# Scatters one batch later, token turn one block later, and a new form of the expert's second product

### What does this kernel compute?

```python
h = _L0_tok_ref(x, channel_weights); h = jnp.concatenate([h, txt], axis=1)     # 64 x 228 x 192
h = h + _L0_attn_ref(_layernorm(h), ...)                                       # 12 heads of 16, causal, with sinks
# feed-forward part on xf = _layernorm(h), N = 64 * 228 tokens, E = 8, H = 512, D = 192
top_p, top_i = jax.lax.top_k(jax.nn.softmax(xf @ gate_w.T), 2)
cap = ceil(1.25 * 2 * N / E)
buf = zeros((E * cap + 1, D)).at[safe].set(x_rep)          # each expert's rows, in order of arrival
z = 2.0 * buf
z = z * rsqrt(mean(z * z, -1) + 1e-6) * norm_w[:, None, :]
g, u = split(einsum('ecd,ehd->ech', z, w13), 2, -1)
y = buf + einsum('ech,edh->ecd', silu(g) * u, w2)
out = (cw[:, None] * y_tok).reshape(N, 2, D).sum(axis=1)   # weighted, back to the tokens
return h + out
```

### What was edited?

In pass 1 GpSimd's step now ends with the scatters of the batch five back (`gone`) and one further scatter follows the loop; TensorE turns `xn` after score block C2, and makes the first half of q and k after `attend(pe, t, 0)`. In the expert part the hidden values and the second weights are each split into a rounded fp32r part and the fp32r rest, and the second product is three fp32r products for each fp32 one; ScalarE makes the rounded part, VectorE the rest. Next weights are prepared in six pieces in the last two tiles of an expert. GpSimd's adds wait for earlier adds only at the first tile of an expert, rows with numbers past the tokens are dropped and not written, and `take_numbers` runs behind `weigh_rows`.

```diff
@@ step_tensor
-            ring("S1 C1 S2")
+            ring("S1 C1 S2 C2")
             if a:
                 turn_xn(pe, a)
-            ring("C2 S3")
+            ring("S3")
+            if t:
+                attend(pe, t, 0)
             if a:
                 make_qk(pe, a, 0)
-            if t:
-                attend(pe, t, 0)
@@ pass1_gpsimd
+                gone = Batch(half, par, 5) if known is None or 0 <= known - 5 < B else None
...
-                if z:
-                    scatter_waits(pool, z, fill)
+                if gone:
+                    scatter_waits(pool, gone, fill)
...
+            scatter_waits(pool, Batch((B - 1) // 2, (B - 1) % 2), None)
@@ make_hid, and the two that are new
         def make_hid(dve, n, j):
             dve.wait_ge(silued, 4 * n + j + 1)
+            nc.vector.tensor_tensor(hid[:, j, :], bank[2 * (j % 2) + 1][:, 0:ROWS], act_g[:, j % 2, :], ALU.mult).then_inc(hid_made, 1)
+
+        def high_hid(act, n, j):
+            act.wait_ge(hid_made, 4 * n + j + 1)
             if j == 0:
-                wait(dve, down, n)
...
+                wait(act, down, n)
+            nc.scalar.activation(hid2[:, j, 0, :], hid[:, j, :], ACT.Copy).then_inc(hid_high, 1)
+
+        def low_hid(dve, n, j):
+            dve.wait_ge(hid_high, 4 * n + j + 1)
+            nc.vector.tensor_tensor(hid2[:, j, 1, :], hid[:, j, :], hid2[:, j, 0, :].bitcast(fp32),
+                                    ALU.subtract).then_inc(hid_low, 1)
@@ expert_down
-                pe.wait_ge(hid_made[j], n + 1)
+                pe.wait_ge(hid_low, 4 * n + j + 1)
                 for s in range(SUB):
-                    ins = nc.tensor.matmul(bank[6 + s // 2][0:TT, D * (s % 2):D * (s % 2 + 1)], hid[:, j, TT * s:TT * (s + 1)],
-                                           w_dn[e_par][:, j, :], start=(j == 0 and s % 2 == 0), stop=(j == 3),
-                                           skip_group_check=True)
+                    dst = bank[6 + s // 2][0:TT, D * (s % 2):D * (s % 2 + 1)]
+                    at = slice(TT * s, TT * (s + 1))
+                    for part, (h_part, w_part) in enumerate(((0, 0), (0, 1), (1, 0))):
+                        ins = nc.tensor.matmul(dst, hid2[:, j, h_part, at], w_dn2[e_par][:, j, w_part, :],
+                                               start=(j == 0 and s % 2 == 0 and part == 0), stop=(j == 3 and part == 2),
+                                               skip_group_check=True)
@@ add_rows
-            pool.wait_ge(y_weighted, n + 1)
             pool.wait_ge(numbered, n + 1)
-            if par:
-                hold(pool, added[0], 16 * SUB * (pair + 1), held)
-            else:
-                hold(pool, added[1], 16 * SUB * pair, held)
+            if first:
+                wait(pool, added[0], 16 * SUB * pair)
+                wait(pool, added[1], 16 * SUB * pair)
+            hold(pool, y_weighted, n + 1, held)
...
-                    in_=ys[par][:, s, :], in_offset=None, bounds_check=TOKENS + ROWS - 1, oob_is_err=True,
+                    in_=ys[par][:, s, :], in_offset=None, bounds_check=TOKENS - 1, oob_is_err=False,
@@ one tile of VectorE
                 make_hid(dve, n, 0)
                 make_z(dve, n1, par1)
-                for j in range(1, 4):
-                    make_hid(dve, n, j)
...
-                split_z(dve, n1)
-                take_numbers(dve, n1, par1, pair1, e + 1 if last and par else e)
+                make_hid(dve, n, 1)
+                low_hid(dve, n, 0)
+                low_hid(dve, n, 1)
+                make_hid(dve, n, 2)
+                weights(2)
+                low_hid(dve, n, 2)
+                make_hid(dve, n, 3)
+                split_za(dve, n1)
+                low_hid(dve, n, 3)
+                split_zb(dve, n1)
+                weights(3)
                 mean_square(dve, n + 2)
                 weigh_rows(dve, n, par)
+                take_numbers(dve, n1, par1, pair1, e + 1 if last and par else e)
@@ one tile of ScalarE
                 silu(act, n, 0)
                 weigh_x(act, n, par)
-                for j in range(1, 4):
-                    silu(act, n, j)
...
-                round_z(act, n + 1)
+                silu(act, n, 1)
+                high_hid(act, n, 0)
+                high_hid(act, n, 1)
+                silu(act, n, 2)
+                weights(2)
+                high_hid(act, n, 2)
+                silu(act, n, 3)
+                round_za(act, n + 1)
+                high_hid(act, n, 3)
+                round_zb(act, n + 1)
+                weights(3)
                 square_rows(act, n + 2, par, pair + 1)
```

More of the change, by code:

```diff
@@ L172, in build @@
         w_qkv = sb("w_qkv", [C1, 2, 3 * D])
-        b_row = sb("b_row", [1, 3 * D])
-        b_fold = sb("b_fold", [1, 3 * D])
         w_out = sb("w_out", [C1, 2, D])
@@ L200, in build @@
         rot_s = sb("rot_s", [TT, 2, 2 * D])
+        b_row, b_fold = (r[0:1, :, :].rearrange("p t n -> p (t n)")[:, 0:3 * D] for r in (rot_c, rot_s))
         qk = sb("qk", [TT, 2, 2 * HEADS, 4, HD], fp32r)
@@ L269, in build @@
         nw = sb("nw", [128, 2])
+        w_dn2 = [sb(f"w_dn2_{i}", [128, 4, 2, D], fp32r) for i in range(2)]
+        hid2 = sb("hid2", [128, 4, 2, ROWS], fp32r)
         w_hi, w_lo = ([pieces[:, 4 * HID * i:4 * HID * (i + 1)].rearrange("p (a n) -> p a n", a=2) for i in pair]
@@ L345, in build @@
         za_split, zb_split = sem("za_split"), sem("zb_split")
-        gate_up = [sem(f"gate_up{j}") for j in range(4)]
+        gate_up = sem("gate_up")
         silued = sem("silued")
-        hid_made = [sem(f"hid_made{j}") for j in range(4)]
+        hid_made, hid_high, hid_low = sem("hid_made"), sem("hid_high"), sem("hid_low")
         down = sem("down")
@@ L363, in setup_sync @@
                 (w_qkv[0:C, :, :], w_attn.rearrange("(c p) n -> p c n", p=C)),
-                (b_row[:, :], b_attn.rearrange("(a n) -> a n", a=1)),
+                (b_row, b_attn.rearrange("(a n) -> a n", a=1)),
                 (rez[:, :], rezero.rearrange("(a n) -> a n", a=1).to_broadcast([C1, 1])),
@@ L396, in setup_sync @@
             sp.wait_ge(folded, 1)
-            sp.dma_start(w_qkv[C:C1, 1, :], b_fold[:, :]).then_inc(bias_placed, 16)
+            sp.dma_start(w_qkv[C:C1, 1, :], b_fold).then_inc(bias_placed, 16)
         x_img = x.rearrange("b (g c) (q r) w -> b (c q) g (r w)", g=NG, r=HALF)
@@ L1300, in load_rows, with weight_piece @@
             sp.dma_start(xr[par][:, :, :], rows_n[n, :, :, :]).then_inc(rows_loaded[par], 16)
-        WP = 4
-        def weight_piece(i):
-            return i // 2, slice(HID * (i % 2), HID * (i % 2 + 1))
+        WP = 6
+        def weight_piece(par, i):
+            if i < 4:
+                c, cols = i // 2, slice(HID * (i % 2), HID * (i % 2 + 1))
+                return w_raw[:, c, cols], w_hi[par][:, c, cols], w_lo[par][:, c, cols], nw[:, c:c + 1]
+            js = slice(2 * (i - 4), 2 * (i - 4) + 2)
+            return w_dn[par][:, js, :], w_dn2[par][:, js, 0, :], w_dn2[par][:, js, 1, :], None
         def round_expert(act, e, par, i):
@@ L1313, in round_expert, with pieces_of @@
                     act.wait_ge(scored_t[8], B)
-            c, cols = weight_piece(i)
-            nc.scalar.activation(w_hi[par][:, c, cols], w_raw[:, c, cols], ACT.Copy, scale=nw[:, c:c + 1]).then_inc(w_rounded, 1)
+            raw, hi, _, scale = weight_piece(par, i)
+            if scale is None:
+                ins = nc.scalar.activation(hi, raw, ACT.Copy)
+            else:
+                ins = nc.scalar.activation(hi, raw, ACT.Copy, scale=scale)
+            ins.then_inc(w_rounded, 1)
         def split_expert(dve, e, par, i):
             dve.wait_ge(w_rounded, WP * e + i + 1)
[L1319 to L1326, removed]
+            raw, hi, lo, scale = weight_piece(par, i)
+            if scale is None:
+                ins = nc.vector.tensor_tensor(lo, raw, hi.bitcast(fp32), ALU.subtract)
+            else:
+                ins = nc.vector.scalar_tensor_tensor(out=lo, in0=raw, scalar=scale, in1=hi.bitcast(fp32), op0=ALU.mult,
+                                                     op1=ALU.subtract)
+            ins.then_inc(w_split, 1)
+        PIECES = ((0, 1), (2, 3), (4,), (5,))
+        def pieces_of(late, par, j):
+            mine = PIECES[2 * late + par] if late is not None else ()
+            return mine[j - 2:j - 1] if j >= 2 else ()
         def square_rows(act, n, par, pair):
@@ L1352, in take_numbers @@
             dve.wait_ge(rows_loaded[par], 16 * (pair + 1))
-            hold(dve, y_weighted, n - 1, held)
+            hold(dve, y_weighted, n, held)
             nc.vector.tensor_copy(w_slot[par][:, :].unsqueeze(2), xr[par][:, :, bass.ds(COL_W + e, 1)])
@@ L1375, in turn_z, with round_za, round_zb, split_za @@
             ins.then_inc(zb_turned, 1)
-        def round_z(act, n):
+        def round_za(act, n):
             act.wait_ge(za_turned, n + 1)
```

(82 more changed lines are left out.)

### Where does the old version spend its time?

One profiled execution on the slowest core, in us unless ns is written; L12 is line 12 of the kernel. 1 busy time (PEld: TensorE's weight loads), 2 busy tenths in 40 slices (PEclk: granted clock), 3 DMA queues, 4 the chain that ended last, 5 costly groups with the idle time before them and its releaser, 6 DMA issues.

```text
span 3109.3 us, 62400 instructions
## 1 busy us (share of the span) xinstructions
PE 2852.4 (92%) x20432; PEld 2539.9 (82%) x20432; DVE 1827.3 (59%) x5319; ACT 1497.5 (48%) x3736; POOL 2019.5 (65%) x2070
## 2 busy tenths in 40 slices
PE   1899999999999999999999985999999999999997
PEld 0788888888888888888878875989898989888997
DVE  2466766676676766677766753444444545444544
ACT  0455555555555555555555553444443444344433
POOL 2567877777777777777777742555565555555555
PEclk9899999999999999999999997999999999999999
DMA  6354445433444433444433303343333343433343
GB/s 182 131 165 156 152 162 172 146 101 101 114 115 115 108 95 104 115 115 115 110 96 102 84 23 74 54 68 48 68 54 68 47 68 54 67 49 66 54 67 44
DMA packets 205961, 297.49 MB, mean 96 GB/s; under 512 B 88374, under 2 KB 167675, under 8 KB 205874
## 3 DMA queue, kind: packets, MB, share of 16 engines
q1 hardware_dynamic: 82994, 243.82, 27.4%
q0 software_dynamic: 122880, 52.55, 12.0%
HBM read 201.73 MB, written 93.90 MB: 95 GB/s over the span
## 4 chain that ended last, share of the span: by engine, by line
PE 32%; issue 22%; POOL 19%; DMA 14%; DVE 6%; ACT 4%; POOLq 1%; DVEq 1%; SPq 0%; ACTq 0%
DMA out<-arena,who 13%; POOL out L1460 10%; PE bank L861 6%; POOL moe_rows L1281 5%; PE bank L979 3%; PE bank L927 3%; DVE arena L1442 3%; PE bank L952 2%; PE bank L954 2%; PE bank L905 2%; PE bank L1029 2%; POOL rstd L706 2%; PE bank L963 1%; PE bank L852 1%; PE bank L929 1%
## 5 line engine op out<-in xcount | busy, mean ns | idle before, releaser
L1460 POOL DMA_INDIRECT out<-arena,who x320 | 596.1, 1863 | 187.4 <-issue 183.2
L1281 POOL DMA_INDIRECT moe_rows<-row,slot x256 | 293.2, 1145 | 349.0 <-issue 324.8
L570 DVE TENSOR_REDUCE top<-bank 114x2 f32<-114x456 f32 (+1 forms) x576 | 352.9, 622 | 240.9 <-PE bank L921 153.4
L1418 ACT ACTIVATE arena<-bank 128x456 f32<-128x456 f32 x320 | 174.9, 547 | 602.4 <-PE bank L1409 600.8
L685 POOL TENSOR_TENSOR arena<-arena 112x896 f32<-112x896 f32 x192 | 402.2, 2096 | 44.4 <-DMA arena<-in_x 44.4
L1432 PE MATMUL bank<-prob,arena 128*114 128x192 f32 x2560 | 429.3, 326 | 0.0
L1432 PEld LDWEIGHTS bank<-prob,arena 128*114 128x114 f32 x2560 | 412.2, 178 | 0.0
L1424 DVE TENSOR_TENSOR arena<-bank,arena 128x456 f32<-128x456 f32 x320 | 201.5, 630 | 209.3 <-ACT arena L1418 207.3
L1449 POOL TENSOR_TENSOR rms<-rms,minus_half 114x4 f32<-114x4 f32 x82 | 85.3, 1040 | 345.3 <-DVE rms L1347 345.3
L725 POOL TENSOR_TENSOR qk<-rot_c,qk 114x384 fp32r<-114x384 f32 x256 | 253.7, 1014 | 44.4 <-ACT qk L746 44.4
L547 ACT ACTIVATE pieces<-bank 64x456 fp32r<-64x456 f32 x384 | 209.2, 545 | 149.3 <-PE bank L905 147.1
(11 more groups left out here) (167 smaller groups left out, 6971.3 us busy)
## 6 DMA issues: line engine op xcount, KB each, us to landing
arena<-in_x SPq DMA_DIRECT2D x64, 2352.0 KB, 11.6
arena<-moe_rows SPq DMA_DIRECT2D x82, 363.4 KB
moe_rows<-filler SPq DMA_DIRECT2D x20, 1453.5 KB
out<-h SPq DMA_DIRECT2D x64, 171.0 KB
out<-arena,who POOLq DMA_INDIRECT x320, 5.0
arena<-in_w_t SPq DMA_DIRECT2D x9, 512.0 KB, 6.7
arena<-in_w_t SPq DMA_DIRECT2D x18, 256.0 KB, 7.1
moe_rows<-row,slot POOLq DMA_INDIRECT x256, 4.1
```

The costliest lines, as they stand in the source:

```text
L570: nc.vector.tensor_reduce(dst, src, AX.X, ALU.max).then_inc(maxed[k], 1)
L1281: nc.gpsimd.indirect_dma_start(out=moe_rows[0:SLOTS, :], out_offset=bass.IndirectOffsetOnAxis(ap=slot[at.par][:, 2 * t + k:2 * t + k + 1], ...
L1460: nc.gpsimd.indirect_dma_start(out=out[:, :], out_offset=bass.IndirectOffsetOnAxis(ap=who[par][:, s:s + 1], axis=0), in_=ys[par][:, s, :], ...
```

### What were the times without the change?

| | before |
|---|---|
| time, median of 3 runs | 3135.77 us (3101.86 to 3137.21) |
| profiled execution: its time / its span | 3111.47 us / 3109.3 us |
| PE busy | 2852.4 us, 92% |
| DVE / ACT / POOL busy | 59% / 48% / 65% |
| chain that ended last | PE 32%, issue 22%, POOL 19%, DMA 14% |
| PE busy in 700 to 1300 us (pass 1) | 560.69 of 600 us, granted clock 0.99 |
| PE busy in 1960 to 2560 us (expert part) | 589.43 of 600 us, granted clock 1.00 |
| POOL busy in the same two stretches | 459.62 and 343.78 us |

### What happened to the run time?

The edit saved 5.6% of the run time.

| | before | after |
|---|---|---|
| time, median of 4 runs | 3136.49 us (3101.86 to 3137.4) | 2950.2 us (2947.09 to 2959.97) |
| ratio to before, 95% interval | | 0.9441 (0.9386 to 0.9497): faster |
| profiled execution: its time / its span | 3111.47 / 3109.3 us | 2948.84 / 2947.0 us |
| PE busy, share of the span | 92% | 95% |
| from the first turn of xn to the last (63 steps of pass 1) | 1744.7 us | 1634.3 us |

The last two lines are taken from the start times in the trace. Of the 162.3 us by which the profiled span is shorter, 110.4 lie in pass 1 and 48.5 in the expert part.

A forecast was written before the change was run, and what follows sets the result against it. The prediction took TensorE to bound both parts; 70 us from pass 1 and 70 us from the expert part took the profiled execution from 3111 to 2971 us, given as 2980 us for the median, range 2905 to 3070.

The forecast's parts named there:

- Pass 1, the mechanism: Pass 1: GpSimd idles 4.14 us before scattering, delaying xn; scattering one batch back removes this and TensorE's 1.36 us stall.
- Pass 1, the size: Pass 1: xn comes only about 1 us earlier; 1.1 us in about 62 steps, 70 us.
- The later turn: Pass 1: TensorE's turn of xn also stands one block later, so the stall should go; no size of its own.
- may give part back: Pass 1: later q and k tighten the chain of rotation and low parts to the next turns; no size given.
- The second product: Expert part: 5.37 us becomes 48 fp32r products taking 4.6 to 4.8 us, 0.6 to 0.8 us less a tile.
- The stall in the up blocks: Expert part: VectorE's 4.89 us wait no longer precedes weighing, freeing the 0.2 us by which the third up block is late.
- The forecast's rival: Expert part: VectorE falls behind, holding up next hidden values 1.5 us in 80 tiles; about 3160 us; slower by over 2%: 0.04.
- The two terms of the expert part: Expert part: shorter second product and freed up-block wait, together 0.9 us in 80 tiles, 70 us.
- the term of pass 1: Pass 1: gain from the lagged scatter and later turn of xn, 1.1 us in about 62 steps, 70 us.

### Why was the prediction right, and which of its terms were mis-sized?

The change took the kernel from 3136.49 to 2950.2 us, a ratio of 0.9441 (0.9386 to 0.9497). The forecast was 2980 us with a range of 2905 to 3070. The main cause is the one-batch lag of GpSimd's scatters in pass 1: put alone into the kernel before, it gave a ratio of 0.9616, 123 us of 3116, and taken out of the changed kernel it cost 87 us (77 us by the steps of pass 1 in the profile).

- **Pass 1, the mechanism: right.** The forecast said that GpSimd idles for the slots of the batch just routed before it scatters, that its first norm, ScalarE's xn and TensorE's turn of xn are late for it, and that the lag ends TensorE's stall. The idle went from 4.14 to 0.21 us, TensorE's waits for xn from 30.3 us in 20 steps to none in the same stretch, and in the whole trace from 101.4 us in 63 waits to 7.6 us in 3.
- **Pass 1, the size: the term was too small.** It was put at 1.1 us a step, 70 us, on the estimate that xn would come only about 1 us earlier. The measured span of 63 steps fell by 110 us. At full clock a step fell from 27.26 to 25.77 us, 1.5 us or 94 us in all, which is what the waits for xn lost (94 us); the remaining 16 us go with the clock, since 13 steps had a stretch at the lower level (1.2 of 2.4 GHz) before and 2 after. Measured from TensorE's turn of yn, the norm's first operation on GpSimd now starts 2.1 us later (1021.47 to 1023.54 us), where it was 3.6 us (1002.55 to 1006.17 us): it gained 1.5 us, not 1.
- **The later turn was counted as part of the cure: it wasn't.** With TensorE's order put back and the lag kept, the kernel took 2943 us, within the interval of the changed kernel, and TensorE did not wait for xn between 900 and 1450 us. That the later q and k "may give part back" agrees in sign with a step 0.15 us longer in the new order, too little for the medians.
- **The second product: mis-sized.** The forecast took 5.37 us for the old form and 4.6 to 4.8 us for the new one, 0.6 to 0.8 us a tile. The new form does take 4.80 us from the start of its first weight load to that of the next product, at 0.100 us for each of 48. But 5.37 us is the merged row from the first start to the modelled end of the last product, while the 4.8 was a count of start-to-start spacings; in that measure the old form takes 5.14 us. The difference is 0.34 us in the product. With TensorE's fp32 form put back alone the median tile took 14.25 us in place of 13.83, so the whole form is worth 0.42 us a tile, 26 us in 79 tiles by the profile, and 34 us of the kernel's time. In spacings, 32 records of the old form are 0.161 us apart, two for each fp32 product, and the 48 new products, each with a weight load of its own, 0.100 us: the product took 7% less and not a quarter, which three fp32r passes for four would have given. The Trainium skill, "FP8 and Floating Point Precision", TensorE Precision Notes, tells of four passes for true fp32; the trace roughly agrees, with 0.32 us for a product of 192 columns against 0.35 us, four times what 192 of the 456 columns of an up product take at its spacing of 0.205 us. The Trainium skill, "TensorE: Matmul & The Clock Gate", LDWEIGHTS (loading the stationary operand), puts a load, in ns, at its columns over 1.2, by estimate 95 ns for 114 columns; the 0.100 us spacing is near it. That the loads set this spacing is not shown: no run changed their number, and with loads as wide, products of 114 columns are 0.09 us apart.
- **The stall in the up blocks: right in kind, too small, and its cause missed.** The forecast was that with numbers taken behind the weighing VectorE's wait for landed adds frees 0.2 us a tile. The up blocks fell from 8.58 to 8.13 us in the median, 0.30 us in the mean; 0.09 of the 0.45 came back with the fp32 product, so it goes with the product's form. What the forecast did not have is a loop: rows are weighed, added and landed, and only then are the next numbers taken, ahead of the next weighing. With that order alone put back the changed kernel took 3016 us, the up blocks 9.00 us and a median tile 14.71 us, near the 14.64 of the kernel before, while with the adds waiting again for the tile before it took 2953 us and no median tile was longer. So the limit was this loop; the waits between the adds were not, once the numbers are taken behind the weighing. The forecast opened with TensorE as the bound of both parts; in the profile of the kernel before, the chain that ended last has the landing of the adds at 13% of the span and their issue at 10%. The forecast's rival, that VectorE's new work and its wait would hold up the next tile, came about in one tile of each expert alone: there VectorE waited about 3.7 us for landed adds, eight times in the trace, and TensorE some 2 us behind it. In the other tiles VectorE waits 1.7 us for TensorE before each weighing.
- **The two terms of the expert part were added as if they stood apart: they don't.** The 79 tiles took 1170.2 us before, 1178.4 us with the new product in the old order of numbers, 1147.8 us with the fp32 product in the new order, and 1121.7 us with both. While the loop set the period, a shorter product gained nothing; behind the new order it gained 26 us.

Together the expert part gave 49 us and not 70, and pass 1 110 and not 70. The errors have opposite signs, so the total of the profiled execution, 163 us, was nearer to the 140 of the forecast than the term of pass 1 was: that part of the agreement is luck.

Left open: the move of numbers was not tried alone in the kernel before, nor was the dropping of rows past the tokens, which is in every expert part measured here but the old one. The six pieces of the next weights, which in the code are spread over the last four tiles of an expert and not two, were not tried apart either.

### What carries over to other kernels?

Where an in-order engine ends its step with work whose inputs come last, give that work to the step after: here it cost one more scatter at the end and gave 3.8%, and the stall that it removed stood on another engine, two hand-offs away. A wait for a DMA on a shared engine should stand behind the work that starts the next such DMA; else issue, landing and that work form a loop with a period of its own, and what is made faster beside it, here TensorE's product, gains nothing until the loop is opened. Take durations that are to be subtracted from each other in one measure, start to start, and price a split fp32r form against fp32 by measured spacings and not by a count of passes: 48 products in place of 16 gave 7% here.

### What did the runs show of the hardware that had not been expected?

- The short stretches at the lower clock in pass 1 went with the stall. Between 150 and 1680 us of the span the trace has eleven of them in the kernel before, whose TensorE stood some 1.5 us before the turn in each step (30.3 us in 20), four with the scatter put back (0.85 us), and none in the six kernels without that stall. No run set the clock apart from the stall, so the link is seen and not shown to be a cause. A step with such a stretch took 28.9 in place of 27.4 us in the kernel before.
- The scatters of the changed kernel land 7.1 us after their issue in the median, against 4.1 us before. In the whole trace ScalarE waits 16.2 us for them before it writes into the rows' buffers again, and TensorE not at all; what they share the DMA engines with was not looked into.
- In one tile of each expert the adds landed late. In one such tile the last add was issued at 2101.13 us and VectorE's wait for it ended at 2111.3 us, some 10 us later, where the median is 5.0; loads of the next expert's weights had been issued from 2097 us, and the DMA share was 1.09 in 2100 to 2105 us, against 0.37 in the mean of 1960 to 2560 us. No run moved these loads, so that they delay the adds is not shown.
- The loop of weighing, adding, landing and taking numbers ran at 14.7 us a tile where its parts, read from the changed kernel, summed to 14.4 to 14.5 us. Which part was longer was not taken apart.
